# Forty of a batch's 96 row sends moved from the routed stage into the next projection

**Profile.** How to read it: one execution, slowest core, us unless ns; L and a number is a source line. 1 busy time by engine, 2 the same in 40 slices (tenths; PEclk the granted TensorE clock), 3 DMA queues, 4 the chain that set the end, 5 groups by cost and what they waited for, 6 DMA issues and landing times. The chain is left out here.

```text
span 3249.3 us, 66407 instructions
## 1 busy us (share of the span) xinstructions
PE 2608.6 (80%) x23308; PEld 1278.5 (39%) x23308; DVE 2416.3 (74%) x5824; ACT 1892.2 (58%) x3062; POOL 1456.9 (45%) x1399
## 2 busy tenths in 40 slices
PE   7999998889999787689999887768999978757600
PEld 3322334432223456542223356633222345647600
DVE  6889966589897557588998466778999755767734
ACT  4467784446778537645778635654677843656600
POOL 1244443313343267303555357511455526728866
PEclk9789998779999899878999899977999989989955
DMA  2333344100110339701232238921223243979943
GB/s 65 137 118 118 127 157 179 50 9 38 42 56 31 151 100 331 242 27 22 41 43 38 62 141 270 299 88 34 34 42 44 34 166 107 330 261 271 286 131 118
DMA packets 243275, 393.03 MB, mean 121 GB/s; under 512 B 21120, under 2 KB 207360, under 8 KB 240384
## 3 DMA queue, kind: packets, MB, share of 16 engines
q1 hardware_dynamic: 174784, 262.91, 23.9%
q0 software_dynamic: 68160, 125.88, 15.5%
HBM read 200.49 MB, written 187.70 MB: 119 GB/s over the span
## 5 line engine op out<-in xcount | busy, mean ns | idle before, releaser
L789 DVE TENSOR_REDUCE mxp<-mx 128x1 f32<-128x512 f32 (+3 forms) x2304 | 1370.5, 653 | 212.2 <-PE mx L590 117.6
L694 ACT ACTIVATE pt<-sc 128x1024 f32<-128x1024 f32 (+3 forms) x1280 | 1095.0, 896 | 499.2 <-PE sc L612 489.5
L586 PE MATMUL mx<-ks,qs 48*128 48x512 f16 (+3 forms) x2560 | 817.4, 379 | 57.4 <-DVE mxp L789 28.4
L627 PE MATMUL pv<-pt,vs 128*32 128x512 f32 (+3 forms) x5120 | 632.1, 567 | 4.7 <-POOL pt L765 2.5
L612 PE MATMUL sc<-qs,ks 50*128 50x512 f16 (+3 forms) x2560 | 599.6, 361 | 35.3 <-ACT pt L694 35.0
L765 POOL TENSOR_SCALAR_AFFINE_SELECT pt<-pt 128x512 f32<-128x512 f32 x256 | 162.4, 634 | 1026.7 <-ACT pt L694 1026.1
L586 PEld LDWEIGHTS mx<-ks,qs 48*128 48x128 f16 x2560 | 211.8, 96 | 689.1 <-DVE mxp L789 625.0
L1348 POOL DMA_INDIRECT x_slots<-x_row,slot x288 | 300.5, 1043 | 108.6 <-issue 101.4
L1378 DVE COPY wt<-w_all 128x1024 f16 x512 | 220.1, 440 | 169.7 <-issue 133.3
L750 POOL DMA_INDIRECT acc<-y_slots,slot x192 | 297.0, 1547 | 54.8 <-issue 53.0
L1280 PE MATMUL px<-id,attn 128*128 128x128 f16 x2048 | 142.4, 225 | 189.3 <-DVE xt L1394 111.3
(11 more groups left out here) (169 smaller groups left out, 3483.6 us busy)
## 6 DMA issues: line engine op xcount, KB each, us to landing
attn<-x_slots SPq DMA_DIRECT2D x128, 576.0 KB
y_slots<-ys SPq DMA_DIRECT2D x128, 512.0 KB
x_slots<-empty SPq DMA_DIRECT2D x64, 576.0 KB, 4.9
w_all<-w_dram SPq DMA_DIRECT2D x16, 2304.0 KB, 19.7
w_dram<-w_out POOLq DMA_DIRECT2D x12, 768.0 KB, 3.9
xs<-xt SPq DMA_DIRECT2D x16, 512.0 KB, 4.3
xin<-x SPq DMA_DIRECT2D x16, 512.0 KB, 6.0
acc_dram<-x SPq DMA_DIRECT2D x16, 512.0 KB, 2.6
```

The lines of the kernel that those rows point to most:

```text
L586: mm = nc.tensor.matmul(mx[at % NMX][:, i * w:(i + 1) * w], qs[lo:lo + M_ROW, q0:q0 + P], ks[lo:lo + M_ROW, kcol(c) + c0:kcol(c) + c0 + w] ...
L627: mm = nc.tensor.matmul(pv[32 * h:32 * h + 32, r:CH], vs[:, QGR[c], j, :], pt[k % NP][:, h, r:CH], start=(j == 0), stop=(k in ends), tile_ ...
L694: nc.scalar.activation(pt[k % NP][:, 2 * pair:2 * pair + 2, r:CH], sc[at % NSC][:, :, 0:CH - r], ACT.Exp, scale=DH ** -0.5).then_inc(s_ex, 1)
L789: nc.vector.reduce_max(mxp[c % 2][:, piece, col:col + 2 * len(heads) - 1:2], mx[at % NMX][:, 0:len(heads) * w].rearrange("p (h w) -> p h w ...
```

**Timings so far.**

- median of 3 runs: 3264.59 us (3249.73 to 3269.22)
- profiled execution, its own time: 3251.03 us
- its span: 3249.3 us
- mean granted clock: 0.888
- TensorE busy: 2608.6 us, 80%
- VectorE busy: 2416.3 us, 74%
- ScalarE busy: 1892.2 us, 58%
- GpSimd busy: 1456.9 us, 45%
- sends in `routed` (L1348): 288, 300.5 us busy, 1043 ns mean
- sends in `attend` (L741): 96, 92.5 us busy, 964 ns mean
- splits of GpSimd in `project` (L338): 12, 25.7 us busy, 2145 ns mean
- hardware queue, software queue: 262.91 MB and 125.88 MB, 23.9% and 15.5% of 16 engines

**Computes.**

```python
def attn(x, Wq, bq, Wk, bk, Wv, bv, Wo, bo):   # 16 heads of 16, 4 key/value groups, causal
    q = rope((x @ Wq + bq) as heads); k = rope((x @ Wk + bk) as groups); v = x @ Wv + bv
    probs = softmax(where(causal, q @ k.T / sqrt(16), -inf))
    return (probs @ v) @ Wo + bo

def ffn(x, gate_w, e_bias, up_w, down_w, shared_up_w, shared_down_w):
    scores = sigmoid(x @ gate_w.T)             # 32 experts in 8 groups
    topk_idx = top 6 of (scores + e_bias) within the best 4 groups
    w = scores[topk_idx] / (sum + 1e-20) * 2.5
    moe = sum over the six of w * (relu(x @ up_w[e].T) ** 2) @ down_w[e].T
    return moe + (relu(x @ shared_up_w.T) ** 2) @ shared_down_w.T

x = layernorm(x + attn(x))
x = layernorm(x + ffn(x))
```

**Patch.** Of the 96 sends of batch 1 and of batch 2, the last 40 are left out of the `routed` stage and issued in the projection that follows it: ten ahead of each of GpSimd's three splits and ten behind the last. GpSimd waits at the end of that projection until all 96 have landed. The sends of batches 0 and 3 stay where they were.

```diff
+LATE = 40
...
-def project(nc, sb, pb, sems, retire, b, xt, xhl, qkv_w, b_hl, ones, rope_cos, rope_sin, id16, qs, ks, vs):
+def project(nc, sb, pb, sems, retire, b, xt, xhl, qkv_w, b_hl, ones, rope_cos, rope_sin, id16, qs, ks, vs, x_row, slot, x_slots, s_sent):
+    late = range(SENDS - LATE, SENDS) if b >= 2 else range(0)
...
-                for c in range(1, NC):
-                    split(c)
+                for c in range(1, NC + 1):
+                    for n in late[len(late) * (c - 1) // NC:len(late) * c // NC]:
+                        i, k = divmod(n, TOPK)
+                        nc.gpsimd.indirect_dma_start(x_slots[(b - 1) % 2], bass.IndirectOffsetOnAxis(slot[(b - 1) % 2][:, i, k:k + 1], 0),
+                                                     x_row[:, i, :], None).then_inc(s_sent, 16)
+                    if c < NC:
+                        split(c)
+                if late:
+                    pool.wait_ge(s_sent, 16 * SENDS * b)
...
 # in routed
     sends = SENDS if b < B - 1 else 0
+
+    late = LATE if b < B - 2 else 0
...
                 for n in range(SENDS):
-                    if sends:
+                    if n < sends - late:
                         send(n)
                     if adds:
                         add(n)
                 if sends:
-                    pool.wait_ge(s_sent, 16 * SENDS * (b + 2))
+                    pool.wait_ge(s_sent, 16 * (SENDS * (b + 2) - late))
```

More of the change, by code:

```diff
@@ L200, in layer @@
                 vs = sb("vs", [P, NG, NT, 32], f32, qkv_ctx)
-                project(nc, sb, pb, sems, retire, b, xt, xhl, qkv_w, b_hl, ones, rope_cos, rope_sin, id16, qs, ks, vs)
+                project(nc, sb, pb, sems, retire, b, xt, xhl, qkv_w, b_hl, ones, rope_cos, rope_sin, id16, qs, ks, vs, x_row, slot, x_slots, s_sent)
                 attend(nc, sb, pb, sems, retire, b, qs, ks, vs, attn, id32, id16, idb, fut,
```

**Effect.** About level: a run takes 0.45% more time than it did.

The changed kernel takes 3273.39 us (median of 13 runs, 3265.33 to 3283.41) against 3262.71 us for the kernel before in the same rounds (13 runs): a ratio of 1.0045, 95% interval 1.0031 to 1.0059, or 10 to 19 us slower. The profiled execution has a span of 3271.8 us.

What follows compares the result with a forecast made beforehand. The prediction took the chain of matmul, eviction and weight copy between TensorE, VectorE and ScalarE, not the full DMA engines, to bound the routed stages; 3264.6 - 8 + 13 gave about 3269 us, range 3243 to 3287.

Steps and rivals of the forecast that it cites:

- 13 us of cost: In the two projections touched: late splits plus the wait for landing add 12 to 18 us, entered as 13 us.
- 8 us of relief: In two routed stages: the last 13 or so groups run without sends, perhaps 0.3 us less each, some 4 us a stage.
- full DMA engines do not set the routed stage's pace: In the routed stages: TensorE does not speed up once sends stop, 222 matmuls in 20 us before, 215 after.
- the 40 us that a stage bound by transfers would give: Strongest opposing case, routed stages: full DMA engines hold loads and stores back, up to 20 us a stage; 3239 us.
- the last split comes late by 8 and 4 us and holds TensorE up: In the two projections: GpSimd's last split ends 44.1 us after the memsets, 8 and 4 us after TensorE's tile needs it.
- the last ten sends and their landing add 0 to 3 us each time: At each projection's end: ten sends take 12.6 us beside about 16 us of tiles and tail; landing wait 0 to 3 us.

**Why the prediction was right, and which of its terms was too small.**

The forecast was 3269 us, within 1% and slightly slower; measured were 3273.39 us, 14.7 us (0.45%) more than the kernel before by the ratio and 10.7 us by the two medians. So the direction was right and the change stayed small. Its size was not right: 13 us of cost less 8 us of relief give 5 us, a third to a half of what was measured, and the range of 3243 to 3287 us was wide enough to hold both.

The main cause is that GpSimd got more work than the projection has room for, and that TensorE waits for the splits that stand behind this work in GpSimd's queue. In the first of the two projections TensorE stood 2.73 and 4.53 us for the second and the third split and then ran at a lower clock; VectorE's last eviction, which ends the stage, came at 68.9 us in place of 56.8. In the second VectorE was done at 65.5 us in place of 60.0, and GpSimd, whose last send's record ended at 61.8 us, came to the barrier at 67.0, 1.5 us behind it. The two projections took 69.7 and 67.5 us, 18.8 us more in all. A kernel that kept all 96 sends in the routed stage and only repeated forty of them in the projection had the same two lengths (69.8 and 67.8) and was 17.9 us slower (12.1 to 23.8). With forty memsets of 1.19 us in place of the sends, and no transfer, the projections were still 6.0 and 2.8 us longer. Against the cost stands a small gain in the routed stages.

- **That full DMA engines do not set the routed stage's pace: right.** The window in which the changed kernel has stopped sending shows a DMA share of 0.83 in place of 1.00, and 547 matmuls of TensorE in 50 us in place of 525. Even this is within the scatter: the kernel that kept its 96 sends ran 535 there at a share of 1.01, and the one that left forty out altogether 537 at 0.82. Leaving them out made the kernel 11.4 us faster (6.5 to 16.3), far from the 40 us that a stage bound by transfers would give.
- **The relief, forecast as 8 us: fair, its size left open.** The ratio gives 11.4 us, the two medians 6.1, the lengths of the stages in seven traces 3.8 us, with a scatter of the same stage that is larger than this. 18.8 less 4 is about the measured 14.7; 17.9 less 11.4 is 6.5, whose uncertainty reaches 14 only just.
- **That the last split comes late by 8 and 4 us and holds TensorE up: right in kind, too small.** Tile 12 of the projection began 49.0 us in and not 39.3, and 48.9 and not 43.3, as that split ended: 9.7 and 5.6 us later. The split ended 1.5 us later than forecast (48.9 and not 47.4), as a send took 1.28 us on average and not 1.26 and a gap stood behind each split. Of the 9.7 us, 5.5 were there one tile earlier, behind the late second split; the wait for the third brought the rest. The load of the last chunk was no hindrance.
- **The term that was mis-sized: the cost of the two projections, put at 13 us; it was 18.8.** 17.6 us of it are the later end of TensorE's and VectorE's work, where 12 us of late splits had been forecast: 3.0 us are the splits' greater lateness and 2.4 the clock. The remaining 1.2 us are GpSimd's own end, in the second projection alone.
- **That the last ten sends and their landing add 0 to 3 us each time: it came out so, 0 and 1.2 us, but in part by luck.** GpSimd's tail was hidden only because the splits were late. With the sends placed 10, 6 and 7 ahead of the three splits and 17 behind the last, no split was late and VectorE was done at 63.4 and 62.5 us, yet the projections took 67.8 and 67.7, because GpSimd ended as late as ever: its last record at 62.0 us, its arrival at the barrier 5.2 us later. The trace of the kernel before already showed such a delay, at the end of its first routed stage's sends, where GpSimd's next instruction waits for the landing:

```profile
1329.51 0.10 POOL L1432 MEMSET n_eps<- 128x1 f32 x1 [4.75 <-DMA x_slots<-x_row,slot]
```

  12.6 us of sends and these 4.75 us are as long as the 17.5 us from tile 12 to VectorE's end in the first projection.
- **Left out of the prediction: TensorE's clock.** Behind the 4.53 us in which it waited for the last split, its matmuls ran at 1.2 GHz and not 2.4: 2.10 us for six of 384 columns in place of 1.15, and 4.06 us from one tile to the next in place of 2.62. From tile 12 to the end of the first projection took 20.7 us in place of 18.3.
- **Left out as well: where a split falls beside VectorE's work.** With the sends placed 10, 6, 7 and 17, an addition of VectorE took 3.02 us beside a split in place of 0.49, TensorE waited 2.80 us behind it and its clock fell. VectorE was done 6.6 and 2.5 us later than in the kernel before, with no split late. So placing the sends better did not bring the old length back.
- **Not a cause: the attention behind.** It was 5.8 us longer in the changed kernel's trace (443.7 and 437.9 us), but a kernel with no late send at all showed 443.7 too, and one with forty late sends 437.5.

With 24 late sends, six in each place, GpSimd's last record ended at 41 us and the projections took 60.4 and 61.4 us. The cost fell from 18.8 to 3.4 us, by more than in proportion, as it should when it comes of a queue that is too long for the stage. The kernel still was 2.6 to 11.7 us slower than the one before, which the projections explain only in part. How much of a length of one trace is chance shows in a projection in which nothing is sent: the second took 60.8 us in the kernel before and 58.0 in the one without the forty sends, at a mean granted clock of 0.50 and 0.71 in its second fifth.

**What to carry to other kernels.**

Before work is moved into a stage for an engine that idles there, add up that engine's whole queue in the stage, up to its arrival at the barrier, and compare it with the stage's length; the idle share alone hides that 40 sends (51 us) do not fit into 57 us beside what is there. Count in the time from the last send's record to the engine's next instruction, 4.75 us in the trace before. Then ask what the moved work stands ahead of: here each send delayed the split that TensorE waits for. Two limits can stand close behind one another: with the late splits gone, GpSimd's tail still kept the projection at 67.8 us. And price what is taken out by what the other engines do when it stops, not by the share of the resource that it frees.

**What the runs showed of the hardware.**

**A send of GpSimd isn't over at the end of its record.** In the run with the sends placed 10, 6, 7 and 17, the last record ends at 1433.70 us. The DMA view of 1433.0 to 1439.4, in slices of 0.16 us, shows the packets of the last two sends and then nothing:

```profile
DMA  9910000099100000000000000000000000000000
GB/s 432 432 58 0 0 0 0 0 461 403 58 0 0 0 0 0 0 0 0 0 0 0 0 0 0 0 0 0 0 0 0 0 0 0 0 0 0 0 0 0
```

The rows are moved by 1434.8, and GpSimd comes to the barrier at 1438.9, 4 us later. With the wait for landing taken out it still comes 3.6 us behind its last record (1431.54 to 1435.1). The Trainium skill ("Perfetto Trace Analysis", section "DMA Instruction — SWDGE (GPSIMD)") says that the record of such an instruction ends when the last descriptor is written, not when the data have moved; the trace agrees, as the last packets run from 0.6 to 1.1 us behind the end of the record. What holds GpSimd for the remaining microseconds no run here shows.

**GpSimd's subtraction and VectorE's addition hold each other up.** The addition `rot<-rc,rs` took 3.02 us beside a split of 2.13 us that began 0.5 us after it, against a median of 0.49; in the kernel before it took 2.44 us when it began with the split. The Trainium skill ("SBUF — State Buffer", section "Who interferes with whom") has it that a VectorE instruction with two inputs in SBUF contends with a GpSimd instruction that reads SBUF; this addition has both inputs there, and the trace agrees. It goes the other way too: in the kernel before, the third split began 0.05 us behind such an addition, which took 0.49, and itself took 2.43 us in place of 2.12.
